# A new opening for a two-layer patch transformer: work on ones first, V's projections ahead of Q and K, and an output projection in halves

## What was changed

- GpSimd writes the tile of ones first, and TensorE multiplies ones by ones six times into an unused bank before the first patches.
- The first loads are cut to one chunk of 128 features each (twelve transfers in place of six), and the second pair of tiles comes in three chunks in place of one. The masks are loaded ahead of w1, wo0 and w2.
- The weight pieces of layer 0 come in the order V, V, Q, K, Q, K (pieces 2, 5, 0, 3, 1, 4). ScalarE takes the high parts of three of them before it empties the turned tokens, and three after.
- VectorE, in place of GpSimd, takes the low parts of the first half's tokens.
- In the first pass V's projections 0 and 1 come first, then Q and K of pairs 0 and 1, V's projection 2, the first scores, and the rest.
- ScalarE's roundings of w1, wo0 and w2 move into the first pass (that of w2 was VectorE's); VectorE's low parts of wo0 move behind the score readings of units 1 and 2; a few small preparations move behind the first pass.
- In every pass the output projection of the first four head pairs does all its products for tiles 0 and 1 and then all for tiles 2 and 3; before, it did the products with the high part of the attention output for all four tiles, and then those with the low part.

```diff
@@ -56,8 +56,9 @@
 PARTS = ((HI, HI), (HI, LO), (LO, HI))
 PIECES = 6
 PIECE = KD * 3 * HDIM // PIECES
-INIT_ORDER = [[0, 3, 1, 4, 2, 5], [0, 1, 3, 4, 2, 5]]
+INIT_ORDER = [[2, 5, 0, 3, 1, 4], [0, 1, 3, 4, 2, 5]]
 QK_PIECES = 4
+WARM = 6
 MAGIC = 1.5 * 2.0 ** 23
 PASSES = 2 * HALVES
 UNITS = QUADS
...
@@ -271,19 +276,24 @@
             cols = slice(s * 2 * P, (s + 1) * 2 * P)
             return [(f"patches{s}", patches[:, :, cols], t["patches"][:, :, cols])]
 
-        def first_chunks(g):
-
-            ks = slice(2 * g, 2 * g + 2)
-            return [(f"tok_w{g}", tok_w[:, ks, :], t["tok_w"][:, ks, :]),
-                    (f"patches0_{g}", patches[:, ks, 0:2 * P], t["patches"][:, ks, 0:2 * P])]
+        def first_chunks():
+
+            return [load for k in range(KF) for load in (
+                (f"tok_w{k}", tok_w[:, k, :], t["tok_w"][:, k, :]),
+                (f"patches0_{k}", patches[:, k, 0:2 * P], t["patches"][:, k, 0:2 * P]))]
+
+        def second_chunks():
+
+            return [(f"patches1_{g}", patches[:, 2 * g:2 * g + 2, 2 * P:4 * P],
+                     t["patches"][:, 2 * g:2 * g + 2, 2 * P:4 * P]) for g in range(KF // 2)]
 
         loads = [
-            *first_chunks(0), *first_chunks(1), *first_chunks(2), *tiles(1),
+            *first_chunks(), *second_chunks(),
             ("tok_bias", tok_bias[:, :], t["tok_bias"]), ("pos", pos[:, :], t["pos"]), *tiles(2), *tiles(3),
             *weights(0, INIT_ORDER[0]), ("bqkv0", bqkv[0][:, :], t["bqkv0"]),
+            ("keep", keep[:, :], t["keep"]), ("masked", masked[:, :], t["masked"]),
             ("w1", raw_w1, t["w1"]), ("wo0", raw_wo[0], t["wo0"]), ("w2", w2[:, :, :], t["w2"]),
             ("b1", b1[:, :], t["b1"]),
-            ("keep", keep[:, :], t["keep"]), ("masked", masked[:, :], t["masked"]),
             ("bo0", bo[0][:, :], t["bo0"]), ("b2", b2[:, :], t["b2"]),
             ("bqkv1", bqkv[1][:, :], t["bqkv1"]), ("alibi", alibi[:, :, :], t["alibi"]),
             ("bo1", bo[1][:, :], t["bo1"]),
@@ -315,13 +325,13 @@
 
         @block.gpsimd
         def _(pool):
+            pool.memset(ones[:, :], 1.0).then_inc(ones_ready, 1)
             pool.memset(ident[:, :], 0.0).then_inc(pool_step, 1)
             pool.wait_ge(pool_step, 1)
             pool.affine_select(out=ident[:, :], in_=ident[:, :], compare_op=ALU.not_equal, fill=1.0, base=0,
                                pattern=[[-1, P]], channel_multiplier=1).then_inc(pool_step, 1)
             pool.wait_ge(pool_step, 2)
             pool.tensor_copy(identb[:, :], ident[:, :]).then_inc(consts, 1)
-            pool.memset(ones[:, :], 1.0).then_inc(consts, 1)
             pool.memset(mhalf[:, :], -0.5).then_inc(consts, 1)
 
             pool.memset(pt[:, 0, :, :], 0.0).then_inc(consts, 1)
...
@@ -395,7 +405,6 @@
                 split_o(7)
 
             power(0, 0)
-            split_all("first")
             power(1, 1)
             pool.wait_ge(loaded["bo0"], 16)
             attention(0, 1)
@@ -470,9 +479,10 @@
             def project_qk(p, pair):
 
                 if pair == 0:
-                    pe.wait_ge(lo_ready, p // HALVES * PIECES + QK_PIECES)
                     pe.wait_ge(xt_lo, (p + 1 + (p >= HALVES) * HALVES) * HT)
                 for which, name in enumerate("qk"):
+                    if pair == 0:
+                        pe.wait_ge(lo_ready, p // HALVES * PIECES + QK_PIECES + (p == 0 and name == "k") * 2)
                     col = which * HDIM + pair * P
                     split_product(a_use((p, name, pair))[:, :], lambda a, k: wqkv[:, a, k, col:col + P],
                                   lambda b, k: xt[:, b, k, :]).then_inc(act_full, 1)
@@ -480,7 +490,10 @@
             def project_v(p, n):
 
                 c, i = n // HT, n % HT
-                if n == 0:
+                if p == 0 and n < 2:
+                    pe.wait_ge(lo_ready, 2)
+                    pe.wait_ge(xt_lo, n + 1)
+                elif n == 0:
                     pe.wait_ge(lo_ready, (p // HALVES + 1) * PIECES)
                 col = 2 * HDIM + c * (HDIM // 2)
                 split_product(a_use((p, "v", n))[:, :], lambda a, k: xt[:, a, k, i * P:(i + 1) * P],
@@ -531,7 +544,7 @@
                 for i in tiles:
                     if pairs[0] == 0:
                         if i == 0:
-                            pe.wait_ge(wo_lo_ready, layer + 1)
+                            pe.wait_ge(wo_lo_ready, 2 * layer + 2)
                         if i % 2 == 0:
                             slots[i // 2] = d_use((p, "out", i // 2))
                     out = slots[i // 2][:, i % 2, 0:D]
...
@@ -598,37 +611,54 @@
 
             def embed(s):
 
-                if s == 0:
-                    slot = d_use(("embed", 0))
+                slot = d_use(("embed", s))
+                if s < 2:
                     for k in range(KF):
-                        if k % 2 == 0:
-                            pe.wait_ge(loaded[f"tok_w{k // 2}"], 16)
-                            pe.wait_ge(loaded[f"patches0_{k // 2}"], 16)
+                        if s == 0:
+                            pe.wait_ge(loaded[f"tok_w{k}"], 16)
+                            pe.wait_ge(loaded[f"patches0_{k}"], 16)
+                        elif k % 2 == 0:
+                            pe.wait_ge(loaded[f"patches1_{k // 2}"], 16)
                         for e in range(2):
-                            mm = pe.matmul(slot[:, e, 0:D], patches[:, k, e * P:(e + 1) * P],
+                            i = 2 * s + e
+                            mm = pe.matmul(slot[:, e, 0:D], patches[:, k, i * P:(i + 1) * P],
                                            tok_w[:, k, :], start=(k == 0), stop=(k == KF - 1))
                     mm.then_inc(dve_full, 1)
                     return
                 pe.wait_ge(loaded[f"patches{s}"], 16)
-                slot = d_use(("embed", s))
                 for e in range(2):
                     i = 2 * s + e
                     if i == TILES - 1:
-                        pe.wait_ge(consts, 2)
+                        pe.wait_ge(consts, 1)
                         turn("first", 1)
                     for k in range(KF):
                         mm = pe.matmul(slot[:, e, 0:D], patches[:, k, i * P:(i + 1) * P], tok_w[:, k, :],
                                        start=(k == 0), stop=(k == KF - 1))
                 mm.then_inc(dve_full, 1)
 
+            def warm_up():
+
+                pe.wait_ge(ones_ready, 1)
+                for _ in range(WARM):
+                    pe.matmul(abank[A_RING - 1][:, 0:P], ones[:, :], ones[:, :], start=True, stop=True)
+
             def attention(p, normalised, fill, fill_more):
 
                 project_v(p, 0)
-                scores(p, 0)
-                project_v(p, 1)
-                project_qk(p, 2)
-                project_qk(p, 3)
-                project_v(p, 2)
+                if p == 0:
+                    project_v(p, 1)
+                    project_qk(p, 0)
+                    project_qk(p, 1)
+                    project_v(p, 2)
+                    scores(p, 0)
+                    project_qk(p, 2)
+                    project_qk(p, 3)
+                else:
+                    scores(p, 0)
+                    project_v(p, 1)
+                    project_qk(p, 2)
+                    project_qk(p, 3)
+                    project_v(p, 2)
                 scores(p, 1)
                 project_v(p, 3)
                 project_qk(p, 4)
@@ -645,8 +675,9 @@
                 project_v(p, 7)
                 if p < PASSES - 1:
                     turn(p, normalised)
-                out_hi(p, range(4))
-                out_lo(p, range(4))
+                for tiles in ((0, 1), (2, 3)):
+                    out_hi(p, range(4), tiles)
+                    out_lo(p, range(4), tiles)
                 attend(p, 2)
                 fill()
                 if p < PASSES - 1:
@@ -672,10 +703,9 @@
                 for i in range(HT):
                     int8_transpose(0, i)
 
+            warm_up()
             for s in range(HALVES * D_OUT):
                 embed(s)
-            project_qk(0, 0)
-            project_qk(0, 1)
             attention(0, 2, lambda: project_qk(1, 0), lambda: project_qk(1, 1))
             attention(1, 3, lambda: up_some(0, 0, 1), lambda: up_some(0, 2, 3))
             up_some(0, 4, 5, 6, 7)
@@ -794,15 +824,25 @@
 
                 empty_v(p, 0)
                 empty_v(p, 1)
+                if p == 0:
+                    round_w1()
+                    act.wait_ge(lo_ready, PIECES)
+                    empty_qk(p, 0, 1)
+                    empty_v(p, 2)
+                    round_wo0()
+                    round_w2()
                 empty_qk(p, 2)
                 empty_q(p, 3)
                 exp(p, 0)
                 empty_k(p, 3)
-                empty_v(p, 2)
+                if p > 0:
+                    empty_v(p, 2)
                 empty_v(p, 3)
                 empty_qk(p, 4, 5)
                 exp(p, 1)
```

(128 more changed lines are left out.)

1 line of the change is left out of this document (removed).

## The computation

```python
h = einsum('bnf,of->bno', patches(x), W) + b + pos_emb          # 768 -> 256
h = h + L0_attn(layernorm(h))      # causal softmax, q k v: 256 -> 16 x 64 each, O: 1024 -> 256
h = h + L0_ffn(layernorm(h))       # 256 -> 1024, relu, fp8-like rounding of h and w2, 1024 -> 256
h = h + L1_attn(layernorm(h))      # causal softmax with ALiBi, the same sizes
h = h + L1_ffn(layernorm(h))       # int8 product 256 x 256 with scales by row and by column

def L0_attn(x):
    q, k, v = x @ Qw + Qb, x @ Kw + Kb, x @ Vw + Vb
    logits = where(causal, NEG_MASK, q @ k.T / 8)
    return (softmax(logits) @ v) @ O_w + O_b
```

## Baseline

| | before |
| --- | --- |
| median of 3 runs, us | 321.03 (320.2 to 321.2) |
| the profiled execution, us | 320.65 |
| its span, us | 318.8 |
| mean granted TensorE clock | 0.974 |
| PE busy | 285.9 us, 90% of the span |
| DVE busy | 233.9 us, 73% |
| ACT busy | 156.0 us, 49% |
| POOL busy | 99.9 us, 31% |
| chain that ended last, by engine | PE 75%, DVE 18%, ACT 3%, issue 2%, DMA 1% |

### Profiler output for the unedited kernel

How to read it: one execution, slowest core, us unless ns; L and a number is a source line. 1 busy time by engine, 2 the same in 40 slices (tenths; PEclk the granted TensorE clock), 3 DMA queues, 4 the chain that set the end, 5 groups by cost and what they waited for, 6 DMA issues and landing times.

```text
span 318.8 us, 7763 instructions
## 1 busy us (share of the span) xinstructions
PE 285.9 (90%) x3352; PEld 237.8 (75%) x3352; DVE 233.9 (73%) x453; ACT 156.0 (49%) x269; POOL 99.9 (31%) x103
## 2 busy tenths in 40 slices
PE   4996999999999999999999899999999999986412
PEld 3885777887897787789887777788888788775401
DVE  0069999789619978970887998797806679789595
ACT  1058534756543466654668344568362546606200
POOL 3026630116335002623141450033262203203463
PEclk9999799999999999999999999999999999999965
DMA  7999100000000000300740000000000000000003
GB/s 215 349 413 395 36 3 0 4 0 3 2 2 2 0 4 1 135 2 2 249 181 0 0 3 3 0 2 2 2 2 2 0 2 2 2 3 2 0 0 132
DMA packets 8753, 17.19 MB, mean 54 GB/s; under 512 B 1296, under 2 KB 6032, under 8 KB 8208
## 3 DMA queue, kind: packets, MB, share of 16 engines
q1 hardware_dynamic: 8720, 16.71, 14.7%
HBM read 15.66 MB, written 1.05 MB: 52 GB/s over the span
## 4 chain that ended last, share of the span: by engine, by line
PE 75%; DVE 18%; ACT 3%; issue 2%; DMA 1%; POOL 0%; DVEq 0%; SPq 0%
PE banks L466 47%; PE dslot L620 5%; DVE pt L1101 4%; PE dslot L502 4%; PE dslot L549 4%; DVE work L1067 3%; PE banks L520 3%; PE dslot L540 3%; PE dslot L541 3%; PE dslot L608 2%; PE dslot L571 2%; DVE xn L932 2%; DVE work L1091 1%; DVE rowsum L1086 1%; DMA early<-patches_dram 1%
## 5 line engine op out<-in xcount | busy, mean ns | idle before, releaser
L466 PE MATMUL banks<-xt,wqkv 128*128 128x512 f32 x384 | 94.4, 401 | 3.8 <-DVE wqkv L968 3.2
L466 PEld LDWEIGHTS banks<-xt,wqkv 128*128 128x128 f32 x384 | 72.7, 190 | 22.0 <-DVE wqkv L968 3.5
L466 PE MATMUL banks<-wqkv,xt 128*128 128x512 f32 x192 | 51.5, 404 | 0.0
L1101 DVE STREAM_TRANSPOSE pt<-work 32x512 f32<-32x512 f32 x64 | 45.0, 703 | 1.2
L375 POOL TENSOR_TENSOR ot_lo<-ot_full,ot_hi 128x512 fp32r<-128x512 f32 x16 | 21.2, 1348 | 74.4 <-ACT ot_hi L771 74.4
L375 POOL TENSOR_TENSOR ot_lo<-early,ot_hi 128x512 fp32r<-128x512 f32 x16 | 20.3, 1292 | 67.4 <-ACT ot_hi L771 67.4
L466 PEld LDWEIGHTS banks<-wqkv,xt 128*128 128x128 f32 x192 | 34.7, 188 | 8.1
L541 PE MATMUL dslot<-wo_lo,ot_hi 128*128 128x256 f32 x128 | 31.1, 280 | 0.0
L754 ACT ACTIVATE work<-banks 128x512 f32<-128x512 f32 x24 | 14.4, 598 | 28.8 <-PE banks L466 28.8
L1123 DVE TENSOR_TENSOR h<-dslot,h 128x256 f32<-128x256 f32 x16 | 6.0, 416 | 29.8 <-PE dslot L549 29.8
L338 POOL TENSOR_TENSOR rstd<-veps,mhalf 128x4 f32<-128x4 f32 (+1 forms) x9 | 12.3, 1366 | 45.1 <-DVE veps L909 45.1
(11 more groups left out here) (115 smaller groups left out, 503.0 us busy)
## 6 DMA issues: line engine op xcount, KB each, us to landing
work<-wqkv_dram SPq DMA_DIRECT2D x6, 512.0 KB, 9.9
early<-wqkv_dram SPq DMA_DIRECT2D x6, 512.0 KB, 6.2
early<-patches_dram SPq DMA_DIRECT2D x3, 768.0 KB, 9.1
ot<-w_dram SPq DMA_DIRECT2D x2, 1024.0 KB, 15.1
wo<-wo_dram SPq DMA_DIRECT2D x1, 1024.0 KB, 15.0
early<-wo_dram SPq DMA_DIRECT2D x1, 1024.0 KB, 10.2
out_dram<-ot SPq DMA_DIRECT2D x4, 256.0 KB, 2.2
early<-tok_w_dram SPq DMA_DIRECT2D x3, 256.0 KB, 4.3
```

The source lines that it names most:

```text
L466: mm = pe.matmul(out, lhsT(a, k), rhs(b, k), start=((k, a, b) == terms[0]), stop=((k, a, b) == terms[-1]))
L1101: last = dve.transpose(pt[rows, q % 2, :, near], S[rows, q % 2, :, :])
```

## On the chip

The edit saved 1.6% of the run time.

| | before | after |
| --- | --- | --- |
| median, us | 320.68 (320.2 to 321.2, 4 runs) | 315.44 (314.78 to 315.95, 4 runs) |
| ratio, 95% interval | | 0.9837 (0.9813 to 0.9861) |
| span of the profiled execution, us | 318.8 | 313.4 |
| PE busy | 285.9 us, 90% | 288.8 us, 92% |
| DVE busy | 233.9 us, 73% | 229.0 us, 73% |

The account below looks back on a forecast made before the run. TensorE was taken to bound the kernel, with VectorE close behind in the first pass. Terms: 4.0 us through the first pass + 0.9 for later passes - 0.4 for moved preparations = 4.5 us, so 316.5 us, range 314.0 to 319.5.

Parts of the forecast that it names:

- preparations moved between the first two: Small preparations put behind the first pass: forecast to lose 0.4 us.
- the first term: Opening and first pass: the pass ends some 3.7 to 4.3 us sooner, entered in the sum as 4.0 us.
- the ones and the finer loads: First embeddings on TensorE: products on ones and finer chunks give back about 2 us of the slow first 24 matmuls.
- the later passes: The three passes after the first: 0.3 us gained in each, 0.9 us in the sum.
- V first: Opening: V's projections ahead of Q and K, with VectorE splitting the tokens, close TensorE's 3.17 us and save 1.6 us.
- The wait of 3.17 us before the first projection: TensorE at 31.69 us: said to have stood for weights' low parts, and to be closed by the change.
- The 1.6 us of slow matmuls: The 24 matmuls behind TensorE's rest: 7.39 us against 5.76 us later, the difference to be saved.
- VectorE sets the end of the first pass: First softmax starts at 38.7 us; the pass ends 3.7 to 4.3 us sooner, not 6.8, and TensorE waits instead.
- The output projection in halves: All passes: hides part of four slot waits, 3.8 us in total; 0.3 us counted for each later pass.

## Looking back

### Why the prediction was right in its sum and wrong in its parts

**The sum.** 316.5 us was forecast, 4.5 us below the 321.0 it set out from, and 315.4 was measured, 5.2 us below before; the range, 314.0 to 319.5, held it. The forecast was 4.0 us up to the end of the first pass, 0.9 us for the three later passes, and 0.4 us lost again to preparations moved between the first two. The traces show 3.8 us and then, with the moved preparations in it, 1.7 us. So the first term was right, though one gain that it was worked down from (2 us for the ones and the finer loads) came to 0.4 us, and that it stood nevertheless is in part luck; the later passes were put too low.

**The main cause.** Two parts of the change account for the gain within the noise. The first is the start of the first softmax, which stood behind two queues that ended almost together: TensorE's scores (done at about 41.5 us, late because GpSimd split the tokens) and VectorE's list of preparations (done at 42.35 us). Moving the token split to VectorE alone gave a ratio of 0.9982, taking wo0's splits, w2's cast and two small preparations of biases out of VectorE's way alone gave 0.9998, and both together gave 0.9906, which is 3.0 us: the softmax then started at 38.10 instead of 42.35 us. The second is the output projection two tiles at a time, which alone gave 0.9927, which is 2.3 us (2.0 by the medians, and 1.9 in the trace once a luckier start of that run is taken off). The product of the two, 0.9906 x 0.9927 = 0.9834, is the 0.9837 of the whole change. Each ratio is known to about 0.2%, so what is left for the ones, the finer loads and V first together is nothing clear of some 1 us. The two parts were not run together without the rest.

**The ones and the finer first loads, 2 us: wrong.** The prediction read the first 24 matmuls (311 ns each against 220) as time that busy work ahead of them would give back. TensorE did run faster: matmuls touched in a microsecond rose from 4 and 3 to 6 and 6 between 5 and 7 us. Without the ones, and with them:

```profile
5.00:6.00 1.00, 1.00 (x4) 0.82 (x3) 0.00 (x0) 0.00 (x0) 0.00 (x0) 1.00 0.85 249
6.00:7.00 1.00, 1.00 (x3) 0.78 (x3) 0.00 (x0) 0.00 (x0) 0.00 (x0) 1.00 0.88 279
```

```profile
5.00:6.00 1.00, 1.00 (x6) 0.90 (x5) 0.00 (x0) 0.00 (x0) 0.00 (x0) 1.00 0.89 256
6.00:7.00 1.00, 1.00 (x6) 0.63 (x4) 0.00 (x0) 0.00 (x0) 0.00 (x0) 1.00 0.75 244
```

(The columns are the stretch, its length, then the busy time of PE, PE's weight loads, DVE, ACT and POOL, the granted clock, the DMA share and GB/s.) But it ran into the loads. They are issued 0.47 us apart on one queue, and eight more of them stand in front of the third pair of tiles, whose patches were issued at 8.87 us, not at 5.70. TensorE waited for them until 16.64 us. The embeddings ended 0.4 us sooner, not 2 us, and without the ones the kernel took 315.04 us where it took 315.44 with them: no worse. In this kernel the ones buy nothing that the times show. What the finer loads are worth by themselves no run here shows.

**The wait of 3.17 us before the first projection: right that it goes, wrong about what it was.** The prediction took the profile's word that TensorE waited for weights' low parts. It waited for GpSimd. The wait had two conditions. The first Q projection needs four weight pieces, and VectorE had the fourth done at 24.48 + 3.49 = 27.97 us, before the wait began. It also needs GpSimd's four token splits, and they ended at 26.05 + 5.54 = 31.59 us, 0.10 us before TensorE started. In the kernel before:

```profile
24.48 3.49 DVE L968 TENSOR_TENSOR wqkv<-work,wqkv 128x1024 fp32r<-128x1024 f32 x3
...
26.05 5.54 POOL L346 TENSOR_TENSOR xt<-xt_full,xt 128x256 fp32r<-128x256 f32 x4 [3.68 <-ACT xt L723]
```

With the token splits on VectorE, and the weights' order as it was, the rest shrank to 0.88 us. The view of waits named VectorE's line, most likely because a later weight piece of the same line was recorded close by. In the kernel before, GpSimd's splits (ns: shortest, median, longest) and VectorE's splits of the weight pieces:

```profile
L346 POOL TENSOR_TENSOR xt<-xt_full,xt x4: 724/1216/2498, 26.1 to 29.9; 128x256 fp32r<-128x256 f32 x4
...
L968 DVE TENSOR_TENSOR wqkv<-work,wqkv x6: 1216/1218/1767, 20.3 to 30.9; 128x1024 fp32r<-128x1024 f32 x6
```

and VectorE's in the kernel with both moves, where GpSimd splits no tokens:

```profile
L971 DVE TENSOR_TENSOR wqkv<-work,wqkv x6: 1217/1220/1221, 20.5 to 31.2; 128x1024 fp32r<-128x1024 f32 x6
```

The same GpSimd instruction took 0.72 us where it began while VectorE split no weights, and 2.50 and 1.71 us where a weight split was already under way; two weight splits that began beside GpSimd took 1.77 and 1.75 us where they take 1.22 alone: they hold each other up. The Trainium skill, "SBUF — State Buffer", section "SBUF: two separate sides", says that GpSimd and a VectorE operation with two SBUF inputs take a shared pair of ports by an exclusive lock for the whole instruction; the rows agree, as the one of 2.50 us ended 0.58 us behind the weight splits that it ran beside, and these kept their usual 1.22 us. VectorE did the four in 1.43 us, 0.36 us each in a row and 0.42 us for a single one. The Trainium skill, "GPSIMD Engine Reference", section 3.1, gives 1.96 times for GpSimd against VectorE on a float32 addition of 2,048 elements; on the 256 elements here it is 0.72 against 0.42 us, 1.7 times, where the two don't meet.

**V first: credited with closing the wait, and not needed.** The kernel after with Q and K first again took 315.03 us, no slower. The parts that bring the tokens and the softmax forward do the work; V first fills TensorE's rest of 1.71 us but puts two more V projections in front of the first scores. The 1.6 us of slow matmuls that were to be saved are saved by the shorter rest alone: before, behind 3.17 us of rest, the granted clock fell to half (1.2 GHz) from 33 to 35 us; with Q first and a rest of 1.71 us it stayed at full speed (2.4 GHz). The kernel before with nothing changed but the token splits on VectorE shows it too: behind a rest of 0.88 us its first 24 projection matmuls took 5.84 us, not 7.39. Before, and then with Q first in the kernel after:

```profile
33.00:34.00 1.00, 1.00 (x4) 0.80 (x3) 1.00 (x4) 0.20 (x2) 0.00 (x0) 0.50 0.11 41
34.00:35.00 1.00, 1.00 (x4) 0.71 (x4) 0.90 (x8) 0.69 (x1) 0.04 (x1) 0.50 0.00 0
```

```profile
33.00:34.00 1.00, 1.00 (x6) 0.79 (x5) 1.00 (x6) 0.61 (x1) 0.00 (x0) 1.00 0.92 304
34.00:35.00 1.00, 1.00 (x6) 0.82 (x5) 0.93 (x6) 1.00 (x1) 0.00 (x0) 1.00 0.46 160
```

**VectorE sets the end of the first pass: right.** The pass was forecast to end 3.7 to 4.3 us sooner although TensorE gained more. VectorE's last turned probabilities ended 3.5 us sooner, a little less than that, and its first addition of the output projection came 3.76 us sooner. VectorE started at 39.54 us, not at 38.7 as estimated, but its pass then took 42.5 us where it had taken 43.2 before, although two splits of wo0 lay in it. They fell into its waits for the exponential as forecast: before, VectorE had stood 1.45 and 0.99 us at these two places, and after it didn't stand there at all.

**The output projection in halves: right in kind, too small.** This is the term that was mis-sized. 0.9 us was forecast for the later passes, with 0.4 us taken off for preparations moved between the first two passes. The traces show 1.7 us gained in those passes, and alone the part is worth about 2 us over all four. TensorE stood there for its PSUM slot, until VectorE had read the last scores out of it. The reason given for so little, that the turned probabilities come right behind the slot, is true in layer 0 only (0.3 us gained in each of its two passes, with a new wait of 0.56 us for turned probabilities); in layer 1 VectorE's way from the last scores to the turned probabilities is 1.1 us shorter, and there the third pass gained 0.9 us, with its slot wait of 0.75 us gone altogether, and the fourth 0.5 us. The preparations cost 0.1 us: the way from the first addition to the first masked scores of the second pass was 3.88 us before and 4.00 after.

### What to carry to other kernels

When two engines' queues reach the same point within a microsecond, shortening either alone can measure as next to nothing (0.9998 and 0.9982 here) while both together pay (0.9906): before dropping a part as worthless, look at which other wait ends just behind it. Where a wait has several conditions, write down when each was met before naming the one to remove. And put work that isn't needed yet where the engine is waiting anyway, behind the point that others wait for.

### What the runs showed of the hardware that was not expected

A GpSimd subtraction of 128x256 float32 took between 724 and 2,498 ns, and VectorE's of 128x1024 1,220 or 1,767 ns, by whether the two ran beside each other; the four splits that GpSimd needed 5.54 us for took VectorE 1.43 us. A rest of TensorE of 1.71 us left the granted clock full, and one of 3.17 us was followed by more than 2 us at half. Between 5 and 7 us the granted clock reads 1.00 in the kernel without the ones while its matmuls run at a slower pace (3 or 4 touched in a microsecond, against 6 with the ones ahead and the same loads), so the slow beginning shows in the durations alone.
